# Causal attention with a gated product: the row maximum by single heads in three PSUM banks, and one exponential for two heads

**Trace summary.** The page is one execution under the profiler, slowest core; times in us unless marked ns, Lnnn a source line. Parts: engine busy times, 40 slices in busy tenths (PEclk is TensorE's granted clock), DMA queues, the critical chain, the costliest instruction groups (busy, mean ns, idle before and its releaser), DMA issues.

```text
span 1070.7 us, 20672 instructions
## 1 busy us (share of the span) xinstructions
PE 924.9 (86%) x7048; PEld 565.0 (53%) x7048; DVE 654.2 (61%) x999; ACT 458.0 (43%) x1007; POOL 260.4 (24%) x294
## 2 busy tenths in 40 slices
PE   0777998999998999899999899988989999888886
PEld 0644464655557454564648446464647646454545
DVE  7874756566666666656576585657465665647214
ACT  0402635454451544535361454535453363536360
POOL 6200115212122124212122222412112212122223
PEclk9875999989999899989999899899999999999899
DMA  6342121220202211030211302031211202120001
GB/s 194 109 128 80 31 71 29 54 74 24 78 18 75 92 42 60 18 121 18 72 30 43 125 16 86 16 111 30 71 28 35 88 21 71 30 70 2 2 1 40
DMA packets 41806, 61.67 MB, mean 58 GB/s; under 512 B 10209, under 2 KB 26593, under 8 KB 39650
## 3 DMA queue, kind: packets, MB, share of 16 engines
q1 hardware_dynamic: 41698, 60.27, 18.1%
HBM read 38.68 MB, written 20.97 MB: 56 GB/s over the span
## 4 chain that ended last, share of the span: by engine, by line
PE 58%; DVE 21%; issue 11%; ACT 4%; POOL 2%; DMA 1%; SPq 1%; DVEq 1%; ACTq 0%; POOLq 0%
PE bank L716 16%; PE bank L692 11%; DVE mx L961 11%; PE bank L704 8%; PE mb L659 7%; PE st L765 6%; PE mb L630 4%; ACT th L553 3%; DVE gated L1002 2%; DVE gated L1010 2%; PE mb L667 2%; PE bank L830 1%; SPq L304 1%; POOL hid L394 1%; DVE o_rows L981 1%
## 5 line engine op out<-in xcount | busy, mean ns | idle before, releaser
L542 ACT ACTIVATE prob<-st 128x512 f32<-128x512 f32 (+3 forms) x768 | 335.4, 492 | 423.4 <-PE st L765 419.6
L961 DVE TENSOR_REDUCE mx<-mb 128x2 f32<-128x768 f32 (+2 forms) x372 | 354.9, 954 | 226.8 <-PE mb L667 169.9
L427 POOL TENSOR_SCALAR_AFFINE_SELECT prob<-prob 128x512 f32<-128x512 f32 x128 | 81.2, 635 | 504.7 <-ACT prob L542 504.6
L765 PE MATMUL st<-qs,ks 50*128 50x512 f32 (+3 forms) x768 | 182.3, 421 | 24.2 <-ACT prob L542 18.9
L659 PE MATMUL mb<-ks,qs 48*128 48x384 f32 (+2 forms) x744 | 162.2, 418 | 44.3 <-DVE mx L961 35.2
L692 PE MATMUL bank<-prob,vals 128*32 128x512 f32 (+3 forms) x1536 | 178.0, 537 | 0.1
L765 PEld LDWEIGHTS st<-qs,ks 50*128 50x128 f32 x768 | 85.5, 191 | 172.9 <-issue 96.9
L394 POOL TENSOR_TENSOR hid<-gated,hid 128x512 fp32r<-128x512 f32 x64 | 84.2, 1316 | 207.1 <-ACT hid L508 207.1
L716 PE MATMUL bank<-xnT,wg 64*128 64x512 f32 x384 | 130.6, 449 | 4.0 <-DVE gated L1002 3.3
L659 PEld LDWEIGHTS mb<-ks,qs 48*128 48x128 f32 x744 | 76.9, 195 | 105.3 <-DVE mx L961 96.3
L716 PE MATMUL bank<-xnT,wu 64*128 64x512 f32 x384 | 128.9, 444 | 2.8 <-DVE gated L1010 2.8
(11 more groups left out here) (130 smaller groups left out, 813.5 us busy)
## 6 DMA issues: line engine op xcount, KB each, us to landing
qk_parts<-qks SPq DMA_DIRECT2D x16, 1024.0 KB, 4.4
qs<-qk_parts SPq DMA_DIRECT2D x192, 64.0 KB, 2.3
ks<-qk_parts SPq DMA_DIRECT2D x192, 64.0 KB, 2.3
xin<-in_L_attn_x SPq DMA_DIRECT2D x8, 1024.0 KB, 6.2
out_y<-xin SPq DMA_DIRECT2D x16, 256.0 KB, 2.2
prob<-in_L_ffn_gate_w SPq DMA_DIRECT2D x1, 1024.0 KB, 7.2
prob<-in_L_ffn_up_w SPq DMA_DIRECT2D x1, 1024.0 KB, 9.6
gacc<-in_L_ffn_down_w SPq DMA_DIRECT2D x1, 1024.0 KB, 4.8
```

The lines of the kernel that those rows point to most:

```text
L427: nc.gpsimd.affine_select(out=own, in_=own, compare_op=ALU.is_ge, fill=0.0, base=0, pattern=[[0, GH], [1, P]], channel_multiplier=-1).then ...
L542: nc.scalar.activation(prob[:, k % PR, h, 0:n], bank[BANK_ST + i % NST][:, 0:n], ACT.Exp).then_inc(exp_done, 1)
L765: nc.tensor.matmul(bank[BANK_ST + (2 * p + r) % NST][:, 0:n], ks[par][at:at + KDIM, pair, j * P:(j + 1) * P], qs[par][at:at + KDIM, pair, ...
L961: nc.vector.tensor_reduce(mx[:, c, :, pair, i], mx_banks(m, first)[:, :, 0:n], AX.X, ALU.max).then_inc(mx_read, 1)
```

**Old kernel.**

| what | before |
| --- | --- |
| time, median of 3 runs | 1071.84 us (1067.66 to 1071.94) |
| the profiled execution, its time and its span | 1072.62 us, 1070.7 us |
| TensorE (PE), matmuls | 924.9 us busy, 86% |
| VectorE (DVE) | 654.2 us busy, 61% |
| ScalarE (ACT) | 458.0 us busy, 43% |
| GpSimd (POOL) | 260.4 us busy, 24% |
| mean granted TensorE clock | 0.931 of full speed |
| chain that ended last, by engine | PE 58%, DVE 21%, issue 11%, ACT 4% |
| chain, by line | maximum on VectorE (L961) 11%, its products (L659) 7%, st products (L765) 6%, mask products (L667) 2% |
| TensorE's weight loads of mb waiting for the maximum | 96.3 us |
| TensorE's weight loads of st waiting for an exponential | 69.7 us |

**Computes.**

```python
x = L0_attn_x                                  # (4, 1024, 256), float32
xn = _layernorm(x)
# attention of xn: 16 heads of 16 columns, q and k rotated
scores = jnp.einsum('bhtd,bhsd->bhts', q, k)
scores = jnp.where(causal, scores, -inf)
attn = softmax(scores) * E ** (-0.5)
s = jnp.einsum('bhts,bhsd->bhtd', attn, v) ... @ w_proj + b_proj
# gated product of xn, 256 -> 1024 -> 256, weights dequantised
h = silu(xn @ Wg.T) * (xn @ Wu.T)
g = silu(h @ Wd.T)
out = x + s * g
```

**Patch.** The scores of one head now take one bank, and three banks (2, 3 and 4) go round for the maxima, one instruction of VectorE for each head. A diagonal tile gets its mask in that instruction, which adds a tile `causal` of zeros and very low numbers and takes the maximum over the sum; the mask products, `sel` and the final maximum over the two halves of the keys are gone. st has two banks, and one exponential on ScalarE reads both; the next st products wait for it. At the end of a slot VectorE takes the last product with U ahead of the shift, and TensorE takes the projection P ahead of the last PV and of the shift's transpose, which stands behind that PV.

```diff
+MXH = 2 * NMX
-NST = 3
-BANK_ST, BANK_MX, BANK_X, BANK_PV, BANK_G, BANK_U = 0, 3, 4, 5, 6, 7
+BANK_ST, BANK_MX, BANK_PV, BANK_G, BANK_U = 0, 2, 5, 6, 7
+NMB = 3
...
-        EXP0, PV0, O0, PAIR0 = 2, PR, 1, NC
+        EXP0, PV0, O0, PAIR0 = 1, PR, 1, NC
...
# ScalarE
-                    for h in range(GH):
-                        i = GH * k + h
-                        act.wait_ge(st_done, count(NPOS * g + i + 1))
+                    for pair in range(HP):
+                        p = HP * k + pair
+                        act.wait_ge(st_done, count(NPOS * g + 2 * p + 2))
...
-                        nc.scalar.activation(prob[:, k % PR, h, 0:n], bank[BANK_ST + i % NST][:, 0:n], ACT.Exp).then_inc(exp_done, 1)
+                        nc.scalar.activation(prob[:, k % PR, 2 * pair:2 * pair + 2, 0:n], st[:, :, 0:n], ACT.Exp).then_inc(exp_done, 1)
...
# TensorE, pe_mx
-                pe.wait_ge(mx_read, count(NMX * g + m))
+                pe.wait_ge(mx_read, count(MXH * g + 2 * tile + 2 - NMB))
...
-                mm = nc.tensor.matmul(dst[:, r, 0:n], qs[par][at:at + KROWS, pair, i * P:(i + 1) * P],
-                                      ks[par][at:at + KROWS, pair, c * CH:c * CH + n], start=True, stop=not diag,
-                                      skip_group_check=True)
-            if diag:
-
-                for half in range(2):
-                    for r in range(2):
-                        at = r * ROWG
-                        mm = nc.tensor.matmul(dst[:, r, n - P + half * ROWG:n], sel[at:at + ROWG, half, :], causal[at:at + ROWG, half, half * ROWG:P],
-                                              start=False, stop=half == 1, skip_group_check=True)
-            mm.then_inc(mx_done, 1)
+                nc.tensor.matmul(mx_bank(2 * tile + r, first)[:, 0:n], qs[par][at:at + KROWS, pair, i * P:(i + 1) * P],
+                                 ks[par][at:at + KROWS, pair, c * CH:c * CH + n], start=True, stop=True).then_inc(mx_done, 1)
...
# TensorE, pe_batch
-                        pe.wait_ge(exp_done, count(NPOS * g + 2 * p + 1))
+                        pe.wait_ge(exp_done, count(EXP0 + HP * NSTEP * g + p))
...
+                elif more:
+                    pe.wait_ge(mx_read, count(mx_end - 2))
+                    pe_p(pe, (s + 3) % SLOTS, order[0], P_BANKS[0])
+                    pe.wait_ge(mx_read, count(mx_end - 1))
+                    pe_p(pe, (s + 3) % SLOTS, order[1], P_BANKS[1])
+                pe_pv(pe, b, s, NSTEP - 1)
                 if not (last and s == SLOTS - 1):
                     pe_ct(pe, g + 1)
-                pe_pv(pe, b, s, NSTEP - 1)
...
# VectorE, dve_mx
-            nc.vector.tensor_reduce(mx[:, c, :, pair, i], mx_banks(m, first)[:, :, 0:n], AX.X, ALU.max).then_inc(mx_read, 1)
+            src = mx_bank(m, first)[:, 0:n]
+            dst = mx[:, r, pair, i:i + 1]
+            dve.wait_ge(mx_done, count(MXH * g + m + 1))
+            if i * P < (c + 1) * CH:
...
+                nc.vector.tensor_tensor_reduce(src, src, causal[:, CH - n:CH], 1.0, dst if c else LOWEST,
+                                               ALU.add, ALU.max, dst).then_inc(mx_read, 1)
+            else:
+                nc.vector.tensor_reduce(dst, src, AX.X, ALU.max).then_inc(mx_read, 1)
...
# VectorE, dve_batch
+                dve_hid(dve, g, s, UNITS - 1)
                 if not (last and s == SLOTS - 1):
                     dve_cs(dve, g + 1)
-                dve_hid(dve, g, s, UNITS - 1)
```

More of the change, by code:

```diff
@@ L63 @@
 CHUNKS_AT = ((0, 1), (1, 0), (0, 1), (0, 1))
-NST = 3
-BANK_ST, BANK_MX, BANK_X, BANK_PV, BANK_G, BANK_U = 0, 3, 4, 5, 6, 7
-P_BANKS = (BANK_X, BANK_MX)
-LT_END = (BANK_X, BANK_G, BANK_U, BANK_MX)
-LT_BANKS = (BANK_X, BANK_G, BANK_U, BANK_ST)
+BANK_ST, BANK_MX, BANK_PV, BANK_G, BANK_U = 0, 2, 5, 6, 7
+NMB = 3
+BANK_CT = BANK_MX + (MXH - 1) % NMB
+P_BANKS = (BANK_MX + (MXH - 3) % NMB, BANK_MX + (MXH - 2) % NMB)
+BANK_X = P_BANKS[1]
+LT_END = (P_BANKS[0], BANK_G, BANK_U, P_BANKS[1])
+V_FIRST = (BANK_CT, BANK_G, BANK_U, BANK_CT)
+LT_BANKS = (BANK_CT, BANK_G, BANK_U, BANK_ST)
 def diagonal(k):
@@ L80, in step_tokens @@
     return first, (c + 1) * CH - first
-assert 2 * NMX == NPOS and NPOS % NST == 0
+assert MXH == NPOS and MXH % NMB == 0
 class Turn:
@@ L128, in build @@
         one = sb("one", [1, 2])
-        causal = sb("causal", [P, 2, P], BF16)
-        sel = sb("sel", [P, 2, P], BF16)
+        causal = sb("causal", [P, CH], BF16)
         wv = sb("wv", [P, 2, KT, E], F32R)
@@ L194, in build @@
         z = (gated, th)
[L195 to L198, removed]
+        st = ctx.enter_context(nc.psum_tensor("st", [P, 2, CH], F32))
+        bank = [st[:, i, :] for i in range(2)] + [ctx.enter_context(nc.psum_tensor(f"bank{i}", [P, CH], F32)) for i in range(2, 8)]
         scratch = nc.dram_tensor("qk_parts", (2, P, PARTS, T), F32, kind="Internal").ap()
@@ L242, in build @@
         v_read = sem("v_read")
-        mx_set = sem("mx_set")
         mx_done = sem("mx_done")
@@ L422, in pool_batch @@
                     if diagonal(k):
-                        pool.wait_ge(exp_done, count(EXP0 + NPOS * g + GH * (k + 1)))
+                        pool.wait_ge(exp_done, count(EXP0 + HP * (NSTEP * g + k + 1)))
                         pool.sem_inc(held_pool, 1)
@@ L447, in _ @@
             nc.gpsimd.memset(ident[:, :], 0.0).then_inc(pool_step, 1)
-            nc.gpsimd.memset(sel[0:ROWG, :, :], 0.0).then_inc(pool_step, 1)
-            nc.gpsimd.memset(causal[0:ROWG, :, :], 0.0).then_inc(pool_step, 1)
+            nc.gpsimd.memset(causal[:, :], 0.0).then_inc(pool_step, 1)
             nc.gpsimd.memset(one[:, :], 1.0).then_inc(consts, 1)
[L451 to L455, removed]
+            pool.wait_ge(pool_step, 2)
+            nc.gpsimd.affine_select(out=causal[:, CH - P:CH], in_=causal[:, CH - P:CH], compare_op=ALU.is_ge, fill=LOWEST,
+                                    base=0, pattern=[[-1, P]], channel_multiplier=1).then_inc(consts, 1)
             nc.gpsimd.affine_select(out=ident[:, :], in_=ident[:, :], compare_op=ALU.not_equal, fill=1.0,
@@ L459, in _ @@
             pool.wait_ge(rope_in, 16 * 4)
-            pool.wait_ge(pool_step, 4)
+            pool.wait_ge(pool_step, 3)
             for r, (src, rows) in enumerate(ROPE_SOURCES):
@@ L503, in act_hid @@
         def act_hid(act, g, unit):
-            n_u = UNITS * g + unit
-            act.wait_ge(h_done, count(n_u + 1 + FREE))
+            act.wait_ge(h_done, count(UNITS * g + unit + 1 + FREE))
             if unit == 0:
@@ L536, in act_batch @@
                     _, n = step_tokens(k)
-                    for h in range(GH):
-                        i = GH * k + h
-                        act.wait_ge(st_done, count(NPOS * g + i + 1))
-                        if h == 0:
+                    for pair in range(HP):
+                        p = HP * k + pair
+                        act.wait_ge(st_done, count(NPOS * g + 2 * p + 2))
+                        if pair == 0:
                             act.wait_ge(pv_done, count(NSTEP * g + k + 1))
-                        nc.scalar.activation(prob[:, k % PR, h, 0:n], bank[BANK_ST + i % NST][:, 0:n], ACT.Exp).then_inc(exp_done, 1)
-                        if k % 3 == 2 and h == 0:
+                        nc.scalar.activation(prob[:, k % PR, 2 * pair:2 * pair + 2, 0:n], st[:, :, 0:n], ACT.Exp).then_inc(exp_done, 1)
+                        if k % 3 == 2 and pair == 0:
                             n_u = UNITS * g + k // 3
@@ L553, in act_batch @@
                             nc.scalar.activation(th[:, :], bank[BANK_G][:, :], ACT.Tanh, scale=gsh[:, t:t + 1]).then_inc(th_done, 1)
-                        if h == 3 and s == 0 and k in KEEP_STEPS:
+                        if pair == 1 and s == 0 and k in KEEP_STEPS:
                             act_keep(act, b, KEEP_STEPS.index(k))
-                        if k % 3 == 1 and k > 1 and h == 1:
+                        if pair == 0 and k % 3 == 1 and k > 1:
                             act_hid(act, g, k // 3 - 1)
-                        if h == 1 and s == 2 and k in (3, 6):
+                        if pair == 0 and s == 2 and k in (3, 6):
                             act.wait_ge(g_read, count(UNITS * g + k // 3 + FREE))
@@ L563, in act_batch @@
                 order = CHUNKS_AT[s]
-                if not (last and s == SLOTS - 1):
-                    act_ct(act, g + 1)
                 if s == 1 and not last:
@@ L571, in act_batch @@
                     act_lt(act, b + 1, 0, LT_END[0])
+                    act_lt(act, b + 1, 1, LT_END[1])
                 act_hid(act, g, UNITS - 1)
                 if s == 1 and not last:
-                    act_lt(act, b + 1, 1, LT_END[1])
+                    act_ct(act, g + 1)
                     act.wait_ge(u_done, count(UNITS * (g + 1) + FREE))
@@ L581, in act_batch @@
                     act_p(act, g + 3, (s + 3) % SLOTS, 1, order[1], P_BANKS[1])
+                if s != 1 and not (last and s == SLOTS - 1) or last and s == 1:
```

(79 more changed lines are left out.)

17 lines of the change are left out of this document (5 added, 12 removed).

**After the run.** Faster: a run takes 0.6% less time than it did.

The changed kernel takes 1060.72 us, median of 20 runs (1056.66 to 1071.07), against 1068.52 us of the kernel before, also of 20 runs: a ratio of 0.994, with a 95% interval of 0.9921 to 0.9958. It is faster by about 8 us by the medians and 6 by the ratio. The median granted clock of TensorE is 0.9355 of full speed in these runs, and 0.937 in 13 runs of the kernel before.

The account below looks back on a forecast made before the run. TensorE, busy 86% of the span and waiting mostly for VectorE's maxima, was taken as the bound: 1072 - 5 (limits) - 21 (masks) - 8 (slot ends) + 5 (preparation) + 5 (collisions) = 1048 us, 8 times in 10 between 1020 and 1080.

Parts of the forecast that it names:

- One limit replaces another of nearly the same size: Main part of a slot: the maximum loop's 1.83 us gives way to a score loop of 1.7 to 1.75; at most 5 us gained.
- The mask products hold 21 us: On TensorE: the mask products hold 2% of the chain of waits, so leaving them out gains about 21 us.
- The slot ends give 8 us: Each slot's end: P no longer waits for the shift and VectorE's U product comes earlier; about 0.5 us in 16 slots.
- The preparation costs 5 us: Preparation, where the maxima bind VectorE: it gets longer, a loss of about 5 us.
- collisions on VectorE 5 us: On VectorE: its maxima grow from about 23 to 29 us a slot; 5 us of that taken as lost.
- some 90 us of dearer maxima: On VectorE: masked maxima priced like the 0.74 us product add some 90 us of work in all.
- The strong way to the slower side: Where VectorE also normalises and transposes, it binds; half the added 90 us returns as TensorE waits, about 1088 us; slower 0.18.

**Why the prediction was right on the direction and wrong on the size.**

The kernel was forecast at 1048 us, 24 us faster; it was 8 us faster by the medians and 6 by the ratio. **The main cause of the outcome:** the new wait for the exponential of two heads took back, inside the main loop of a slot (from its first to its last score products), what the missing mask products gave. The loop of slot 1 took 44.1 us before and after, at the same clock of 0.96. With the score part alone put into the kernel before, the kernel took 1088 us, 18 to 20 us more. What is left as gain is the reordered end of a slot, 12 us in sum (260.3 to 248.0 us), less 1.5 us of longer preparation; at like clock the loops are even about 6 us longer. So the direction was right for one of its reasons only, the slot ends, and partly by luck: the main loop, from which most of the gain was to come, gave none.

- *One limit replaces another of nearly the same size, a gain of at most 5 us.* This is the step that failed: at like clock the swap cost 16 to 20 us. Without mask products the loop of slot 1 took 43.1 us under the old limit and 44.1 under the new one, and with the score part alone put into the kernel before all loops together took about 20 us more. The size of the new loop was right: 1.73 us between score products, forecast 1.7 to 1.75. But the 1.83 us that I set against it was the distance of the maximum's products at one place, and the score products there followed each other after 1.27 us. Before, 29% of the score products started within 0.2 us of the end of the exponential that they wait for, after it 54%. The plainest sign is the last slot, which has no maxima: its loop went from 37.0 to 41.1 us at nearly the same clock, and with half of the exponential's columns it came back to 37.4.
- *The mask products hold 21 us.* At equal clock about right: the loop without them took 43.1 us in place of 44.1, 16 us in 16 slots. As a net gain it was too much: with only the masks left out, the kernel before was 3 to 4 us faster, as its granted clock fell from 0.937 to 0.9195. In the changed kernel the clock was 0.9355, so there it was the score wait, not the clock, that took the gain.
- *The slot ends give 8 us.* Right in kind, and too small: 12 us, and with the old order put back alone the kernel took 1092.3 us, 32 us more, of which about 23 us go with a lower clock.
- *The preparation costs 5 us, and collisions on VectorE 5 us, from some 90 us of dearer maxima.* The preparation cost 1.5 us. VectorE's busy time grew by 50 us and not by 90: masked maxima follow each other after 0.68 us at 512 elements, less than the 0.74 they were priced at, and the read of the accumulator runs beside the next one. A plain maximum in place of the masked one took 35 us off VectorE and made the changed kernel 7 us faster, about 12 at like clock: near the 10 us set down for both.
- *The strong way to the slower side was VectorE.* TensorE's wait for the maxima fell from 96.3 to 17.9 us, and its wait for the exponentials rose from 69.7 to 157.2: the larger danger lay with ScalarE. VectorE was not without a part: the gated products' wait for it rose from 35.7 to 88.7 us. That wait stayed with a plain maximum (84.3) and with half of the exponential's columns (85.8), and was 40.0 with the score part undone; what makes it was not settled.

Set side by side at like clock, −16 (masks) + 20 (score part) − 12 (ends) + 1.5 (preparation) makes −6.5 us against −6 to −8 measured. It is no exact ledger, since the parts hang together: with the score part undone and two banks for the maxima, the changed kernel took 1087.4 us. The dearer maxima, about 8 us in the loops, and the third bank, which no run measured alone, are left out of it; that they cancel is only inferred.

**What to carry to other kernels.**

The distance between two instructions at one place of a timeline is no step of the loop: before a new wait is set against an old one, see whether the old one held the same products, and look for a stretch where the old wait is missing, as in this last slot. A bank given to one loop is taken from another, and an instruction that covers two buffers makes its producer wait for both. Compare stretches at the same granted clock, in every experiment alike, and then ask what the clock does to the sum.

**What the runs showed of the hardware that was not expected.**

- Small changes of work and order went with another granted clock of TensorE, and that clock moved the time by about as much as the change of work itself, or more. Median clocks were 0.937 before, 0.9355 after, 0.9195 without mask products, 0.927 with half exponentials, 0.930 with a plain maximum and 0.9135 with the old slot end; at 0.44 us for each microsecond at half clock this took back about 16 us in one case and added 23 in another. In slot 6 of the changed kernel such a stretch shows in the matmuls themselves: after TensorE had stood 0.66 us for VectorE's product, the gated products took 0.79 us, at a granted clock of 0.50, where they otherwise take 0.39; the same place of the kernel before shows it too. What sets it off was not settled.
- A maximum with an added mask is two instructions on VectorE, 0.754 and 0.142 us at 512 elements, against 0.680 us for a plain one. But the read overlaps what follows: two masked maxima in a row start 0.68 us apart and two plain ones 0.61, and 512 masked maxima cost VectorE 35 us more, not 90 or more.
